# Graph attention and neighbour maximum over an edge list: other operations, earlier offsets, another cut of the tiles, and a mean row in three bfloat16 parts

### What is the reference?

```python
h = jnp.maximum(_layernorm(x), 0.0)
Wh = (h @ W).reshape(N, H, D)                      # H = 4 heads of D = 32
e = s_src[:, None, :] + s_dst[None, :, :]          # s = Wh summed against a
e = jnp.where(e >= 0, e, 0.2 * e)
e = jnp.where(adj[:, :, None] > 0, e, NEG_INF)
x = x + elu(einsum('ijh,jhd->ihd', softmax(e, axis=1), Wh))

h = jnp.maximum(_layernorm(x), 0.0)
x = x + max over the neighbours j of h[j]          # 0 for a row without neighbours
```

### What was edited?

Tiles 10-31 are cut into batches of 7, 7, 6 and 2. `offsets(k + 1)` moves in TensorE's order to the end of round k, ahead of the last packs. The one-hot comparison is scaled by 1/n (n: edges of the row) so that its bound is a constant 1, which lets several tiles be compared in one instruction; it becomes a stage of its own (`one_hot_rows`) behind `finish_rest`, and the distances of a whole batch are kept. The index arithmetic has fewer instructions, the -1 of the ELU is added with the last sum, and the mean row is split into three bfloat16 parts, so that its product with `dnone` is three bfloat16 products.

```diff
-    cuts = [1, 2, 4, 7, 10, 16, 22, 28, tiles]
+    cuts = [1, 2, 4, 7, 10, 17, 24, 30, tiles]
...
-        near = sbl("near", [P, NN, MAXB * P], F16)
+        near = sbl("near", [P, SIZE * P], F16)
...
-                    if n >= NN:
-
-                        act.wait_ge(r_ready, n - NN + 1)
-                    nc.scalar.activation(near[:, n % NN, 0:B * P], iota2[:, 0:B * P], ACT.Abs, bias=mid[:, u:u + 1], scale=0.5).then_inc(near_ready, 1)
+                    if k:
+
+                        act.wait_ge(r_ready, plan.unit0[k])
+                    nc.scalar.activation(near[:, at:at + B * P], iota2[:, 0:B * P], ACT.Abs, bias=mid[:, u:u + 1],
+                                         scale=per_n[:, u:u + 1]).then_inc(near_ready, 1)
...
-                    nc.tensor.matmul(ps[:, 6 + t % 2, 0:D + H], dnone[:, t - tl[0], :], mwh[:, :], start=False, stop=True).then_inc(agg_done, 1)
-
+                    for h in range(3):
+                        last = nc.tensor.matmul(ps[:, 6 + t % 2, 0:D + H], dnone[:, t - tl[0], :], mwh3[:, h, :], start=False, stop=(h == 2))
+                    last.then_inc(agg_done, 1)
+
+            offsets(0)
             for k in range(NBT + 2):
-                if k < NBT:
-                    offsets(k)
                 max_back(k - 2)
...
+                pack_to(words_done(k, 3))
+                if k + 1 < NBT:
+                    offsets(k + 1)
                 pack_to(words_free(k, 3))
...
+                n = mark(V.tensor_scalar(per_n[:, 0:nu], Xk[:, :, K + 1], 0.5, None, ALU.max))
+                need(n)
+                mark(V.reciprocal(per_n[:, 0:nu], per_n[:, 0:nu]))
...
-                for u in range(nu):
-                    B = batch[u][5]
-                    n = plan.unit0[k] + u
-                    at = plan.at[k] + plan.off[k][u]
+            def one_hot_rows(k):
+
+                batch = plan.batches[k]
+                nu = len(batch)
+                for us in ([range(nu)] if nu < 3 else [range(0, nu // 2), range(nu // 2, nu)]):
+                    B0 = plan.off[k][us[0]]
+                    B1 = plan.off[k][us[-1]] + batch[us[-1]][5]
+                    dve.wait_ge(near_ready, plan.unit0[k] + us[-1] + 1)
+                    V.tensor_scalar(Rm[:, plan.at[k] + B0:plan.at[k] + B1, :].rearrange("p b q -> p (b q)"), near[:, B0 * P:B1 * P], 1.0, None,
+                                    ALU.is_lt).then_inc(r_ready, len(us))
                     yield
-                    dve.wait_ge(near_ready, n + 1)
-                    V.tensor_scalar(Rm[:, at:at + B, :].rearrange("p b q -> p (b q)"), near[:, n % NN, 0:B * P], half_n[:, u:u + 1], None,
-                                    ALU.is_lt).then_inc(r_ready, 1)
...
-                for u, unit in enumerate(batch):
-                    ub = slice(plan.block0[k] + plan.off[k][u], plan.block0[k] + plan.off[k][u] + unit[5])
-                    n = mark(V.tensor_tensor(kq[:, ub], qpos[:, 0:unit[5]], meta[:, ub, 0], ALU.subtract))
+                for B, run in itertools.groupby(range(nu), lambda u: batch[u][5]):
+                    run = list(run)
+                    nr, b0 = len(run), plan.block0[k] + plan.off[k][run[0]]
+                    ub = slice(b0, b0 + nr * B)
+                    n = mark(V.tensor_tensor(kq[:, ub].rearrange("p (u b) -> p u b", u=nr),
...
-                yield from apart(V.tensor_scalar(line(ex[:, 0:nt, :]), line(ex[:, 0:nt, :]), 1.0, -1.0, ALU.min, ALU.add))
-                yield from apart(V.tensor_tensor(line(xs[:, g, :]), line(ex[:, 0:nt, :]), line(xs[:, g, :]), ALU.add))
+
+                yield from apart(V.scalar_tensor_tensor(out=line(xs[:, g, :]), in0=line(ex[:, 0:nt, :]), scalar=1.0,
+                                                        in1=line(xs[:, g, :]), op0=ALU.min, op1=ALU.add))
...
+            def split_mean():
+
+                dve.wait_ge(mean_ready, 2)
+                step(V.tensor_copy(mwh3[:, 0, :], mwh[:, :]))
+                step(V.tensor_tensor(mwh[:, :], mwh[:, :], mwh3[:, 0, :], ALU.subtract))
+                step(V.tensor_copy(mwh3[:, 1, :], mwh[:, :]))
+                V.tensor_tensor(mwh3[:, 2, :], mwh[:, :], mwh3[:, 1, :], ALU.subtract).then_inc(mean_split, 1)
...
                 together(*when(plan.tiles(k - 3), finish_rest, k - 3))
+                together(*when(new, one_hot_rows, k))
                 take_words(k, 1)
+                if k == 2:
+                    split_mean()
```

More of the change, by code:

```diff
@@ L1 @@
+import itertools
 from contextlib import ExitStack
@@ L450, in edge_path @@
     NA = 6
-    NN = 2
     wh_table = nc.dram_tensor("wh_table", [N, WX], F32).ap()
@@ L505, in edge_attention @@
         wd = sbl("wd", [P, plan.word_room])
-        wi = sbl("wi", [P, UK], I32)
+        wi = near[:, 0:2 * UK].bitcast(I32)
         cand = sbl("cand", [P, UK * BITS], I32)
@@ L509, in edge_attention @@
         mid = sbl("mid", [P, U])
-        half_n = sbl("half_n", [P, U])
+        per_n = sbl("per_n", [P, U])
         part = sbl("part", [P, max(len(b) * b[0][4] for b in plan.batches)])
@@ L515, in edge_attention @@
         sq = sbl("sq", [P, RING, H])
-        jq = sbl("jq", [P, 5, SIZE])
+        jq = sbl("jq", [P, 3, SIZE])
         e = sbl("e", [P, RING, H])
@@ L535, in edge_attention @@
         ex = sbl("ex", [P, U, D])
-        dnone = sbl("dnone", [P, U, P])
+        dnone = sbl("dnone", [P, U, P], BF16)
         h1b = sbl("h1b", [P, U, D])
         mwh = sbl("mwh", [P, D + H])
+        mwh3 = sbl("mwh3", [P, 3, D + H], BF16)
         stats = sbl("stats", [P, 8, 6])
@@ L557, in edge_attention @@
         mean_done, mean_ready, s_copied = sem("mean_done"), sem("mean_ready"), sem("s_copied")
+        mean_split = sem("mean_split")
         x_ready, off_done, r_ready, xb_ready = sem("x_ready"), sem("off_done"), sem("r_ready"), sem("xb_ready")
@@ L652, in _ @@
             ch.step(nc.gpsimd.memset(tri[:, :], 1.0))
-            nc.gpsimd.affine_select(out=tri[:, :], in_=tri[:, :], compare_op=ALU.is_gt, fill=0.0,
+            ch.step(nc.gpsimd.affine_select(out=tri[:, :], in_=tri[:, :], compare_op=ALU.is_ge, fill=0.0,
+                                            base=0, pattern=[[1, P]], channel_multiplier=-1))
+            nc.gpsimd.affine_select(out=tri[:, :], in_=tri[:, :], compare_op=ALU.not_equal, fill=0.5,
                                     base=0, pattern=[[1, P]], channel_multiplier=-1).then_inc(consts, 1)
@@ L739, in diagonals @@
                 for j, t in enumerate(tl):
-                    nc.scalar.activation(dnone[:, j, :], ident[:, :], ACT.Copy, scale=none[:, t:t + 1]).then_inc(dnone_ready, 1)
+                    nc.scalar.activation(dnone[:, j, :], identb[:, :], ACT.Copy, scale=none[:, t:t + 1]).then_inc(dnone_ready, 1)
             def distances(k):
                 for u in range(len(plan.batches[k])):
-                    n, B = plan.unit0[k] + u, plan.batches[k][u][5]
+                    at, B = plan.off[k][u] * P, plan.batches[k][u][5]
                     act.wait_ge(mid_ready, k + 1)
-                    if n >= NN:
-                        act.wait_ge(r_ready, n - NN + 1)
-                    nc.scalar.activation(near[:, n % NN, 0:B * P], iota2[:, 0:B * P], ACT.Abs, bias=mid[:, u:u + 1], scale=0.5).then_inc(near_ready, 1)
+                    if k:
+                        act.wait_ge(r_ready, plan.unit0[k])
+                    nc.scalar.activation(near[:, at:at + B * P], iota2[:, 0:B * P], ACT.Abs, bias=mid[:, u:u + 1],
+                                         scale=per_n[:, u:u + 1]).then_inc(near_ready, 1)
             def one_hots(k):
@@ L958, in aggregate @@
                     if t == 0:
-                        pe.wait_ge(mean_ready, 2)
+                        pe.wait_ge(mean_split, 1)
                     pe.wait_ge(dnone_ready, t + 1)
-                    nc.tensor.matmul(ps[:, 6 + t % 2, 0:D + H], dnone[:, t - tl[0], :], mwh[:, :], start=False, stop=True).then_inc(agg_done, 1)
+                    for h in range(3):
+                        last = nc.tensor.matmul(ps[:, 6 + t % 2, 0:D + H], dnone[:, t - tl[0], :], mwh3[:, h, :], start=False, stop=(h == 2))
+                    last.then_inc(agg_done, 1)
+            offsets(0)
             for k in range(NBT + 2):
-                if k < NBT:
-                    offsets(k)
                 max_back(k - 2)
@@ L1086, in extract @@
                     src = wdk[:, :, 0:K]
+                if k:
+                    dve.wait_ge(r_ready, plan.unit0[k])
                 yield from apart(V.tensor_scalar(wi[:, 0:nu * K].rearrange("p (u k) -> p u k", u=nu), src, 1.0 / WORD, None, ALU.mult))
@@ L1131, in rows_of_edges @@
                     dve.wait_ge(sel_done, k)
+                if k:
+                    dve.wait_ge(near_ready, plan.unit0[k])
+                dve.wait_ge(x_ready, k + 1)
+                n = mark(V.tensor_scalar(per_n[:, 0:nu], Xk[:, :, K + 1], 0.5, None, ALU.max))
+                need(n)
+                mark(V.reciprocal(per_n[:, 0:nu], per_n[:, 0:nu]))
```

(45 more changed lines are left out.)

### What did one profiled run look like?

How to read it: one execution, slowest core, us unless ns; L and a number is a source line. 1 busy time by engine, 2 the same in 40 slices (tenths; PEclk the granted TensorE clock), 3 DMA queues, 4 the chain that set the end, 5 groups by cost and what they waited for, 6 DMA issues and landing times. The chain is left out here.

```text
span 521.8 us, 9162 instructions
## 1 busy us (share of the span) xinstructions
PE 358.8 (69%) x2522; PEld 261.1 (50%) x2522; DVE 367.7 (70%) x1433; ACT 224.1 (43%) x721; POOL 329.7 (63%) x359
## 2 busy tenths in 40 slices
PE   0929586678878989895858453467666677677763
PEld 0824142335646656564858453245544555465542
DVE  6996975689777969798878856456556566665652
ACT  0743040304332353536254144456556566655651
POOL 6964435351777474777777602677777777777771
PEclk9978567777997798896758686586888787876888
DMA  7974999998999999922222200122222222222221
GB/s 279 424 291 159 370 404 339 362 395 340 367 385 370 380 366 403 358 75 70 66 54 73 50 31 30 57 55 52 61 58 63 65 62 67 70 72 72 68 75 39
DMA packets 27860, 96.20 MB, mean 184 GB/s; under 512 B 6624, under 2 KB 13152, under 8 KB 19616
## 3 DMA queue, kind: packets, MB, share of 16 engines
q1 hardware_dynamic: 15360, 71.51, 34.7%
q0 software_dynamic: 9344, 19.75, 15.6%
q10 hardware_dynamic: 3104, 4.33, 2.3%
HBM read 89.14 MB, written 6.42 MB: 183 GB/s over the span
## 5 line engine op out<-in xcount | busy, mean ns | idle before, releaser
L687 POOL DMA_INDIRECT G<-wh_table,idx x146 | 150.0, 1028 | 102.0 <-DVE idx L1203 59.2
L1398 POOL DMA_INDIRECT G<-h_table,idx x146 | 138.3, 947 | 49.1 <-issue 39.0
L1484 DVE TENSOR_TENSOR_SCAN S<-Fl,S,psf 128x128 f32<-128x128 f32 x107 | 51.3, 480 | 67.4 <-PE psf L1443 57.8
L1443 PE MATMUL psf<-identf,G 128*128 128x128 f32 x146 | 55.2, 378 | 58.9 <-DMA G<-h_table,idx 58.1
L840 PE MATMUL psf<-adjf,packw 128*128 128x512 f16 x256 | 77.1, 445 | 17.9 <-DMA adjf<-in_adj_dram 17.9
L1458 PE MATMUL psf<-Sb,OL 128*128 128x128 f32 x292 | 71.8, 337 | 0.2 <-DVE rows_out L1508 0.2
L1422 ACT COPY Sb<-psf 128x128 f32<-128x128 f32 x146 | 38.8, 266 | 74.8 <-PE psf L1449 74.0
L1443 PEld LDWEIGHTS psf<-identf,G 128*128 128x128 f32 x146 | 23.9, 164 | 89.6 <-DMA G<-h_table,idx 87.5
L1408 ACT ACTIVATE dg<-identb,keep 128x128 bf16<-128x128 bf16 x146 | 58.9, 404 | 2.6 <-PEq L470 2.6
L1458 PEld LDWEIGHTS psf<-Sb,OL 128*128 128x128 f32 x292 | 57.1, 243 | 0.4 <-ACT Sb L1422 0.4
L957 PE MATMUL psf<-G,OQ 128*128 128x132 f32 x292 | 45.6, 308 | 13.0 <-DVE G L1265 13.0
(11 more groups left out here) (162 smaller groups left out, 641.4 us busy)
## 6 DMA issues: line engine op xcount, KB each, us to landing
adjf<-in_adj_dram SPq DMA_DIRECT2D x64, 1024.0 KB, 13.1
G<-wh_table,idx POOLq DMA_INDIRECT x146
G<-h_table,idx POOLq DMA_INDIRECT x146, 2.6
out_dram<-rows_out SPq DMA_DIRECT2D x32, 64.0 KB
wh_table<-OQ ACTq DMA_DIRECT2D x7, 272.0 KB, 8.4
h_table<-h1b ACTq DMA_DIRECT2D x3, 384.0 KB
xsf<-in_x_dram SPq DMA_DIRECT2D x2, 512.0 KB, 9.6
xsf<-in_x_dram SPq DMA_DIRECT2D x2, 256.0 KB, 4.5
```

The costliest lines, as they stand in the source:

```text
L687: pool.indirect_dma_start(G[:, plan.at[k] + b, :], None, wh_table, bass.IndirectOffsetOnAxis(ap=idx[:, n:n + 1], axis=0)).then_inc(gathere ...
L1398: pool.indirect_dma_start(G1[:, n % NG, :], None, h1_table, bass.IndirectOffsetOnAxis(ap=idx[:, n:n + 1], axis=0)).then_inc(found[n % NG], 16)
L1443: nc.tensor.transpose(ps[:, 1 + m % 2, 0:P], G1[:, m % NG, :], ident[:, :]).then_inc(tr_done, 1)
L1484: V.tensor_tensor_scan(S[:, n % 5, :], Fl[:, n % 3, :], ps[:, 1 + n % 2, 0:P], start, ALU.mult, ALU.max).then_inc(scan_done, 1)
```

### How long did it take before?

| | |
|---|---|
| time, median of 3 runs | 522.8 us (517.61 to 523.1) |
| the profiled execution's own time | 523.53 us |
| its span, first to last instruction | 521.8 us |
| mean granted TensorE clock | 0.783 of full speed |
| busy: TensorE, VectorE, ScalarE, GpSimd | 358.8, 367.7, 224.1, 329.7 us |
| gathers of the first stage / of the second (GpSimd busy) | 150.0 us / 138.3 us, 146 each |
| second stage begins (first gather) | 328.66 us |

### What was predicted before the run?

Loads bound the attention stage until about 220 us, then GpSimd's gathers and a serial tail; the second stage stays. Gathers starting earlier (5 us) plus a shorter tail (6 us) give 11 us, so 512 us, range 503 to 520.

### Did it help?

The kernel now needs 0.87% more time.

The changed kernel takes 528.17 us (median of 24 runs, 522.49 to 535.25), the kernel before beside it 523.35 us (24 runs, 517.61 to 526.51): a ratio of 1.0087, 95% interval 1.0063 to 1.0111. It is slower, by about 4.8 us.

What follows compares the result with a forecast made beforehand.

Steps and rivals of the forecast that it cites:

- forecast gain: Whole kernel: 5 us from an earlier run of gathers plus 6 us from the tail, 11 us, so 512 us.
- the run of gathers: GpSimd's gathers, 203.92 to 295.19 us, end of attention stage: same blocks, only the start moves, 5 us earlier.
- shorter rounds turn into waiting for words: Loading stretch until about 220 us: VectorE loses perhaps 2 us in a batch, most of which becomes waiting.
- the tail: Serial work behind the last gather: 2 tiles in place of 4 save 5 us, shorter finish 1 us.
- the second stage: 146 gathers for the neighbour maximum, from 328.66 us: hardly touched, about 193 us stay.
- The rival: TensorE's order: early offsets delay packs, DMA gaps eat the tail's gain, 524 us; slower by over 1%: chance 0.07.
- The three bfloat16 products: Per tile, in place of one float32 product: taken as no difference.

### Why was the prediction wrong?

**The main cause.** The change puts the offsets of the next batch, a small product that needs the batch's extracted edges, ahead of the last packs in TensorE's fixed order. (A pack turns a loaded half tile of the adjacency into words, and so frees its buffer for the next load.) TensorE then stands until VectorE has extracted that batch: 13.75 us for the second part of tile 0. Nothing is packed meanwhile, so no adjacency buffer comes free. Six loads of 1 MB can be under way, and the DMA engines run on for those 14 us; then they run dry (share 0.36 between 65 and 70 us, 0.99 in the kernel before). The loads set the pace until about 220 us, so a part of what is lost there stays lost: in the profiled executions the last load starts at 215.6 us where it was 213.6 us, at 213.3 us with the offsets back in their old place, and at 219.1 us with the early offsets alone (executions that lie up to 2.6 us off their kernels' medians). Shown by runs: the early offsets alone, put into the kernel before, cost 7.3 us (529.38 us, ratio 1.015, interval 1.009 to 1.021); and with the old cut in both, beside each other on one chip, the other operations took 526.77 us with the early offsets (1.0118, 1.0083 to 1.0153) and 522.64 us with the old ones (1.0014, 0.9976 to 1.0052). The changed kernel with the offsets back in their old place took 523.79 us (1.0036, 1.0001 to 1.0072) where the change took 528.17 us (1.0087, 1.0063 to 1.0111).

**The steps that failed.** The stall explains why the kernel became slower; it does not explain why the forecast gain is missing, since with the offsets back the kernel took 523.79 us and not 512. For that two terms of the sum failed. The first is that the run of gathers would start 5 us earlier. It was read as the idle time of GpSimd just before that run (5.43 us), as if VectorE's shorter rounds could fill it. The run started 1.1 us earlier, and 2.6 us earlier with the offsets back (201.37 us against 203.92). The prediction itself had said that the loads set the pace and that shorter rounds turn into waiting for words; the 5 us did not follow from it. The waiting came, if not all for that reason: VectorE is busy 12 us less and waits 22.8 us for words against 9.5 us, but with the offsets in their old place it waits 14.5 to 15.2 us, so only 5 to 6 of the 13.3 us come with the other operations and the rest with the stall. With cut and offsets both as before and only the other operations left in, the kernel took 522.64 us, ratio 1.0014: no gain that shows. The Trainium skill, page "Perfetto Trace Analysis", section "Roofline", says that a single active core is bounded by its 16 DMA engines, at about 435 GB/s in aggregate. The trace does not contradict it: 373 GB/s on the mean from 50 to 204 us in the kernel before, with small gathers among the loads.

**The second failed term: the tail was right in itself, what stands before it was not.** From the first operation on the last batch's gathered rows to the second stage it took 30.5 us before and 24.5 us after; 6 us were forecast. But the prediction held the run of gathers equal, since its blocks are equal in number, and so let the tail start where it did. What the last rounds wait for is not its end: it is the gathers of the first two of the four batches, and these are now 42 blocks and not 36. Six blocks at 1.25 us, the usual pace of a gather in this run, are 7.5 us, and VectorE's third round from the end began at 263.03 us, after a wait of 7.73 us for gathers, where it was 255.50 us. From there to the last batch it took 42.6 us, as before (42.7 us). So the tail's 6 us are eaten, and in the times the two cuts are not told apart: with the offsets in their old place the new cut took 523.79 us and the old one 522.64 us, with intervals that overlap; with the early offsets the old cut came to a ratio of 1.0118 (1.0083 to 1.0153), no less than the new one (1.0087). A gain or loss of about 0.5% by the cut is not resolved.

**The rival was named and priced too low.** The prediction's strongest way to the other side was this very mechanism (offsets ahead of packs, buffers free later, gaps in the DMA, with seven-tile batches that lengthen the rounds), as something that could eat the tail's gain and end at 524 us; slower by over 1% had a chance of 0.07. Early offsets alone cost 7.3 us, as much as the 6 us forecast for the tail or more. The stall could have been priced from the kernel before: extraction of the second hub batch (the second part of tile 0) runs there from 51.21 to 63.8 us, 12.6 us, in which TensorE packed two tiles. A fixed order makes that whole extraction a wait for TensorE.

**Right besides:** the second stage stayed at 193 us (193.1 before, 193.5 after). The three bfloat16 products were not tried by themselves; they stood in the run with cut and offsets as before, which came out at 1.0014.

### What carries over to other kernels?

An engine with a fixed order pays for every wait at the place where it stands: before an instruction is moved ahead, ask how late its input can come, and what behind it frees a buffer for a transfer that sets the pace. How long a stall the loads can ride out has an upper bound that can be read off: here six buffers of 1 MB, about 16 us at the 390 GB/s of that stretch (an estimate), less what is already loaded, and waits to be packed, when the stall begins. 13.75 us was too long.

A longer gap of this kind stands at a place that the change did not touch. In the kernel before TensorE packs one tile at 17.5 us and the next at 43.35 us; between them it has other products, waits 7.29 us for the extraction of the first batch ahead of that batch's offsets, and works on that batch. From 35 to 45 us the DMA engines stand nearly still:

```profile
36.16 0.56 PE L894 MATMUL psf<-X,tri 128*128 128x4 f32 x2 [7.29 <-DVE X L1118]
43.35 1.97 PE L840 MATMUL psf<-adjf,packw 128*128 128x512 f16 x8
```

```profile
35.00:40.00 5.00, 1.69 (x29) 1.55 (x29) 4.07 (x21) 2.24 (x4) 0.00 (x0) 0.50 0.14 45
40.00:45.00 5.00, 4.94 (x42) 3.86 (x38) 3.19 (x16) 1.50 (x2) 0.13 (x1) 0.69 0.00 0
```

The changed kernel has the same gap (shares 0.16 and 0.01). That the order of TensorE makes this gap too is read from the timeline alone, and what closing it would bring was not tried.

A smaller last batch shortens the tail only by as much as the batches ahead of it do not grow: ask what the last rounds wait for, not only when the last transfer ends.
